# Moving shared-expert work, weight casts and start-up loads in an eight-core macaron block

## The edit

The shared units of the first FFN no longer run beside normalization and router. One unit instead of two follows each routing item (31 up to the last routing item, then one behind it), the last 48 stay beside the combination, and the other 176 run between expert tiles, where 80 ran before. The casts were 3 at the start, 5 in the first FFN, and 24 in attention: 6 each ahead of keys, values and queries, and 6 at the end. They become 9 beside the first routing, 7 ahead of keys, 4 ahead of values and 12 beside the second routing; a new wait of GpSimd (CASTS) holds the 9 and the 12 until the top 8 of all tokens are found. SyncE issues the constants ahead of x, GpSimd issues the first shared blocks only after x has landed, and three memsets go from DVE to GpSimd.

```diff
--- before.py
+++ after.py
@@ -37,8 +37,6 @@
 NSW = 4
 NCG = 10
 
-CASTS_AFTER = {7: 5}
-
 
 C_I192, C_I64, C_KV, C_TOKV, C_IOP, C_AP4, C_F32 = 0, 192, 256, 272, 288, 289, 293
 C_ID, C_LTRI, C_ONE, C_128, C_SU, C_TU, C_BF = 0, 128, 256, 384, 512, 576, 640
@@ -89,10 +87,7 @@
             gb = u[1] * 16 + b + NSW
             if gb < 16 * (u[1] + 1):
                 pending.extend(sw(gb))
-        for it in pending[:2]:
-            plan.append(it)
-            if it[2] == 3:
-                cast(CASTS_AFTER.get(it[1], 0))
+        plan.extend(pending[:2])
         del pending[:2]
 
     def cast(n):
@@ -111,13 +106,10 @@
             plan.append(("LNS", 0, g))
             plan.extend(("LNA", 0, t) for t in range(4 * g, 4 * g + 4))
             plan.append(("LOG", f, g))
-            for u in rest[:8]:
-                unit(u)
             plan.append(("TOP", f, g))
-            for u in rest[8:16]:
-                unit(u)
-            rest = rest[16:]
-        per = 2
+        plan.append(("CASTS", f))
+        cast(9 if f == 0 else 12)
+        per = 1 if f == 0 else 2
         for it in route(f):
             plan.append(it)
             for u in rest[:per]:
@@ -162,14 +154,14 @@
                 plan.extend(("LNA", 1, t) for t in range(4 * g, 4 * g + 4))
 
     def attention():
-        cast(6)
+        cast(7)
         for t in range(NT + 1):
             if t < NT:
                 plan.append(("K", t))
             if t >= 1:
                 plan.append(("KL", t - 1))
         plan.append(("WQ",))
-        cast(6)
+        cast(4)
         plan.append(("KLE",))
         for t in range(NT + 2):
             if t < NT:
@@ -198,12 +189,10 @@
                     plan.append(("LOG", 1, g))
                     plan.append(("TOP", 1, g))
         plan.extend(sw(18, 19))
-        cast(6)
 
     plan.append(("LOAD",))
+    plan.append(("XIN",))
     plan.extend(sw(*range(NSW)))
-    plan.append(("XIN",))
-    cast(3)
     ffn(0)
     attention()
     ffn(1)
@@ -326,7 +315,7 @@
     d_y = [sem(f"d_y{i}") for i in range(2)]
     d_cg = [sem(f"d_cg{k}") for k in range(NCG)]
     d_wk, d_wv, d_wq, d_out = sem("d_wk"), sem("d_wv"), sem("d_wq"), sem("d_out")
-    dve_ms = sem("dve_ms")
+    dve_ms, pool_ms = sem("dve_ms"), sem("pool_ms")
     pe_tr, act_tr = sem("pe_tr"), sem("act_tr")
     pe_log, pe_cnt, pe_end, pe_v, pe_w, pe_inv = (sem(f"pe_{n}") for n in ("log", "cnt", "end", "v", "w", "inv"))
     pe_s1, pe_s2, pe_m1, pe_m2 = (sem(f"pe_{n}") for n in ("s1", "s2", "m1", "m2"))
@@ -376,13 +365,12 @@
             for it in plan:
                 k = it[0]
                 if k == "LOAD":
+                    for dst, src in ((cbf, cbf_in), (cf16, cf16_in), (cf32, cf32_in), (b1, b1_in), (sb1, sb1_in)):
+                        e.dma_start(out=dst[:, :], in_=src).then_inc(d_cst, 16)
                     xs = x_in.rearrange("(t p) d -> p t d", p=128)
                     for g in range(4):
                         e.dma_start(out=r3(x_sb[:, g * 4096:(g + 1) * 4096], D),
                                     in_=xs[:, g * 4:g * 4 + 4, :]).then_inc(d_x[g], 16)
-                        if g == 0:
-                            for dst, src in ((cbf, cbf_in), (cf16, cf16_in), (cf32, cf32_in), (b1, b1_in), (sb1, sb1_in)):
-                                e.dma_start(out=dst[:, :], in_=src).then_inc(d_cst, 16)
                 elif k == "LNA" and it[1] != 1:
                     a = it[1] * NT + it[2]
                     e.wait_ge(dve_u, a + 1)
@@ -406,6 +394,9 @@
                 if k == "LOAD":
                     for dst, src in ((wr, wr_in), (rb, rb_in), (b2x, b2x_in), (bqkv, bqkv_in)):
                         e.dma_start(out=dst[:, :], in_=src).then_inc(d_cw, 16)
+                    e.memset(view(W1O, 16384), 0.0).then_inc(pool_ms, 1)
+                    e.memset(view(0, 14336), 0.0).then_inc(pool_ms, 1)
+                    e.memset(view(SWO + 32768, 8192), 0.0).then_inc(pool_ms, 1)
                 elif k == "SW":
                     gb, q = it[1:]
                     f, b = gb // 16, gb % 16
@@ -426,6 +417,8 @@
                 elif k == "XIN":
                     for g in range(4):
                         e.wait_ge(d_x[g], 16)
+                elif k == "CASTS":
+                    e.wait_ge(dve_top, 4 * it[1] + 4)
                 elif k == "CAST":
                     r = it[1] * 256
                     e.dma_start(out=wbf[r:r + 256, :], in_=w_in[r:r + 256, :]).then_inc(d_cast, 16)
@@ -434,7 +427,7 @@
                     n = f * NTL + j
                     if j == 0:
                         e.wait_ge(dve_tidx, f + 1)
-                        e.wait_ge(dve_ms, 3)
+                        e.wait_ge(pool_ms, 3)
                         for i in range(3):
                             e.wait_ge(d_u[i], 16 * sum(1 for a in range(2 * NT * f, 2 * NT * f + NT) if a % 3 == i)
                                       + (16 * sum(1 for a in range(NT) if a % 3 == i) if f else 0))
@@ -588,7 +581,7 @@
                     if c == 3:
                         t = tc * 4 + ts
                         e.wait_ge(act_tr, tr["CWT", f, 1])
-                        e.wait_ge(dve_ms, 4 + f)
+                        e.wait_ge(dve_ms, 1 + f)
                         mm(o, cwT[0:66, t * 128:t * 128 + 128], b2x[:, dc * 512:dc * 512 + 512], True, False)
                     for hk in range(8):
                         gb = f * 16 + c * 4 + 2 + hk // 4
@@ -805,12 +798,7 @@
             e.wait_ge(d_cst, 16 * 5)
             for it in plan:
                 k = it[0]
-                if k == "LOAD":
-                    e.memset(view(0, 14336), 0.0).then_inc(dve_ms, 1)
-                    e.memset(view(W1O, 16384), 0.0).then_inc(dve_ms, 1)
-                    e.memset(view(SWO + 32768, 8192), 0.0).then_inc(dve_ms, 1)
-                    e.wait_ge(dve_ms, 3)
-                elif k == "LNS":
+                if k == "LNS":
                     ln, g = it[1:]
                     if ln == 0:
                         e.wait_ge(d_x[g], 16)
@@ -838,6 +826,8 @@
                 elif k == "LNA":
                     ln, t = it[1:]
                     a = ln * NT + t
+                    if a == 0:
+                        e.wait_ge(pool_ms, 3)
                     if a >= 3:
                         lp, tp = (a - 3) // NT, (a - 3) % NT
                         e.wait_ge(pe_tr, tr["LNA", lp, tp])
```

## What the kernel has to compute

```python
# x: (8, 2048, 1024), one sequence per core
x = x + 0.5 * ffn(layernorm(x))
x = x + attn(layernorm(x))
x = x + 0.5 * ffn(layernorm(x))          # the same weights as the first

def ffn(x):       # 64 routed experts, top 8, hidden 256; 2 shared, hidden 2048
    probs = softmax(x @ router_w + router_b)
    tw, ti = top_k(probs, 8); tw = tw / sum(tw)
    routed = sum_e cw[e] * (silu(x @ w1[e] + b1[e]) @ w2[e] + b2[e])   # cw[e] = tw where ti == e, else 0
    shared = sum_s silu(x @ sw1[s] + sb1[s]) @ sw2[s] + sb2[s]
    return routed + shared

def attn(x):      # 64 landmarks
    q, k = softmax(x @ Wq + bq), softmax(x @ Wk + bk)      # over channels
    v = x @ Wv + bv
    kl = k.reshape(64, 32, 1024).mean(1)
    return (q @ kl.T) @ ((kl @ k.T) @ (k * v))
```

## Where the time went without the edit

| | |
|---|---|
| median of 3 executions | 3623.38 us (3593.42 to 3729.21) |
| the profiled execution's own time | 3594.51 us |
| span in the profile, slowest core | 3593.0 us (cores 3500.3 to 3593.0) |
| PE busy | 2346.0 us (65%) |
| DVE busy | 1381.1 us (38%) |
| ACT busy | 978.7 us (27%) |
| POOL busy | 1192.8 us (33%) |
| chain that ended last | DMA 37%, PE 35%, DVE 10%, issue 9% |
| of it, stores of y | 21% |

### Its profile

How to read it: one execution, slowest core, us unless ns; L and a number is a source line. 1 busy time by engine, 2 the same in 40 slices (tenths; PEclk the granted TensorE clock), 3 DMA queues, 4 the chain that set the end, 5 groups by cost and what they waited for, 6 DMA issues and landing times.

```text
span 3593.0 us, 51850 instructions; the slowest of 8 cores (3500.3 to 3593.0 us)
## 1 busy us (share of the span) xinstructions
PE 2346.0 (65%) x17456; PEld 1367.3 (38%) x17734; DVE 1381.1 (38%) x1953; ACT 978.7 (27%) x1689; POOL 1192.8 (33%) x1191
## 2 busy tenths in 40 slices
PE   2577655667777667654269524566788889888551
PEld 1233323444444445322124212333455556555220
DVE  3326421223232223488422313353233334333677
ACT  1221212233333333211112212121344444444110
POOL 1000023334444444465200000001444555444675
PEclk9789877888898888887599756788999999999885
DMA  9319269998888988899979985903888887798899
GB/s 196 60 37 122 30 131 211 213 226 203 212 216 208 211 202 216 227 286 264 199 87 115 120 109 68 120 0 62 260 272 266 252 246 259 230 268 247 252 317 303
DMA packets 209096, 675.63 MB, mean 188 GB/s; under 512 B 66346, under 2 KB 66922, under 8 KB 189648
## 3 DMA queue, kind: packets, MB, share of 16 engines
q0 software_dynamic: 144160, 446.19, 62.0%
q1 hardware_dynamic: 64688, 226.11, 16.5%
HBM read 1058.68 MB, written 284.16 MB: 374 GB/s over the span
## 4 chain that ended last, share of the span: by engine, by line
DMA 37%; PE 35%; DVE 10%; issue 9%; ACT 3%; POOL 3%; another core or an unknown queue 2%; DVEq 0%; SPq 0%; ACTq 0%; POOLq 0%
PE p L492 32%; DMA y_dram<-arena 21%; DMA arena<-y_dram,sidx 6%; DMA arena<-w,widx 4%; PE p L506 3%; DMA u_dram<-arena 3%; DVE arena L979 3%; DMA arena<-u_dram,tidx 2%; POOL arena L467 2%; DVE st L823 2%; DMA arena<-wbf,widx 1%; DVE x_sb L988 1%; DVE arena L955 1%; ACT arena L756 1%
## 5 line engine op out<-in xcount | busy, mean ns | idle before, releaser
L492 PE MATMUL p<-arena 128*128 128x128 bf16 (+5 forms) x10223 | 1368.6, 291 | 555.9 <-DVE arena L979 186.2
L492 PEld LDWEIGHTS p<-arena 128*128 128x128 bf16 (+2 forms) x10392 | 806.0, 104 | 1117.2 <-issue 756.4
L979 DVE COPY arena<-p 128x512 f32<-128x512 f32 x764 | 494.2, 685 | 1058.1 <-DMA y_dram<-arena 681.0
L506 PE MATMUL p<-cbf_sb,arena 128*128 128x128 bf16 x3440 | 306.7, 241 | 444.1 <-DVE arena L847 360.1
L756 ACT ACTIVATE arena<-p,b1sel 128x128 bf16<-128x128 f32 x764 | 239.4, 364 | 1033.5 <-PE p L492 1029.4
L443 POOL DMA_INDIRECT arena<-u_dram,tidx x382 | 383.4, 1004 | 404.9 <-PE p L506 282.2
L492 PE MATMUL p<-uT,arena 128*128 128x512 bf16 x1969 | 487.1, 399 | 10.8 <-issue 3.8
L506 PEld LDWEIGHTS p<-cbf_sb,arena 128*128 128x128 bf16 x3440 | 245.4, 109 | 464.4 <-issue 463.8
L748 ACT COPY arena<-p 128x1024 bf16<-128x1024 bf16 x382 | 386.7, 1012 | 80.2 <-PE p L506 79.4
L425 POOL DMA_DIRECT2D arena<-sw x128 | 71.1, 580 | 1003.1 <-PE p L492 1003.0
L467 POOL DMA_INDIRECT arena<-y_dram,sidx x256 | 339.0, 1324 | 189.7 <-DVE x_sb L988 75.1
(11 more groups left out here) (104 smaller groups left out, 732.8 us busy)
## 6 DMA issues: line engine op xcount, KB each, us to landing
y_dram<-arena SPq DMA_DIRECT2D x382, 512.0 KB
wbf<-w POOLq DMA_DIRECT2D x32, 2048.0 KB, 80.7
arena<-sw POOLq DMA_DIRECT2D x128, 256.0 KB, 9.7
x_sb<-x SPq DMA_DIRECT2D x4, 2048.0 KB, 37.9
u_dram<-arena SPq DMA_DIRECT2D x32, 256.0 KB, 8.3
out<-x_sb SPq DMA_DIRECT2D x16, 512.0 KB, 7.9
arena<-u_dram,tidx POOLq DMA_INDIRECT x382
arena<-y_dram,sidx POOLq DMA_INDIRECT x256, 13.5
```

What stands on the lines that cost most here:

```text
L492: return e.matmul(out=out, lhsT=lhsT, rhs=rhs, start=start, stop=stop, skip_group_check=True)
L506: ins = e.transpose(out=dst[:, dk * 128:dk * 128 + 128], in_=src[:, dk * n:dk * n + n], identity=idn)
L979: e.tensor_copy(out=yt[n % 2][:, dc * 512:dc * 512 + 512], in_=p01[:, dc * 512:dc * 512 + 512]).then_inc(dve_y, 1)
```

## Timing with the edit

The kernel now needs 5.2% less time.

The changed kernel took 3424.91 us as a median, against 3629.44 us for the kernel before in the same sets of executions: a ratio of 0.9484, 95% interval 0.942 to 0.9547. It is faster by about 190 us; 3380 had been forecast, with 3280 to 3500 as range. The ratio compares only executions in which no group of cores ran slowed, so it is not the quotient of the two medians (0.944).

A forecast was written before the change was run, and what follows sets the result against it. The prediction took order and DMA, not TensorE, to bound the kernel around the change. Terms of -220 front, +80 tile loop, -100 query stage and +10 second routing sum to -230, from 3594 (median 3623) to about 3380 us, range 3280 to 3500.

The forecast's parts named there:

- normalization alone: Before the first expert tile: without shared units, a chain of short DVE, PE and ACT steps, ending near 155 us.
- Halving the units beside routing: First routing: keeps about 100 us of DVE work and half its units, taking about 140 instead of 197 us.
- The gain at the front: Up to the first expert tile: product near 570 us before, first weights near 350 after, 220 us gained.
- The nine casts: Beside the first routing: start with it, about 17 us per 2 MB cast, ending near 310 us.
- The tile loop: Between expert tiles: 96 more units add about 200 us of PE work, much filling idle time; 80 us given back.
- The forecast's 70 us: Between expert tiles: eight more shared weight blocks, half a cast each, add about 70 us of transfers.
- The query stage: Attention's queries: 120 us of waits for stores of u that queue with casts; without casts there, 100 us gained.
- Twelve casts beside the second routing: Second routing: the casts need about 200 us and fit into its 225; 10 us lost.
- The strongest case against it: Second routing's casts at half rate delay weights 180 us, first tile loop stretches 300; about 3700 us; slower overall 0.03.

## Review

### Why the prediction was right, and where a term was off

**What made the kernel faster.** Two things of about equal weight, and a smaller one. Shared units left the normalization stretch: with the 64 of them put back, and their weight blocks issued in time, the kernel took 0.9711 of the time of before, against 0.9484 with the whole change, so they are worth about 80 us. The float32 to bfloat16 casts left the query stage of attention: moved alone, in the kernel before, they gave a ratio of 0.9803 (0.976 to 0.9846), about 70 us, and put back alone they cost about 88 us. Each figure that compares two ratios is good to some 45 us either way; in the traces, keys start 57 us later with the units put back, and the casts show as 64 to 73 us (attention up to the second indices 89 or 80 us, of which the second FFN gives back 25 or 7). Loading constants first and clearing buffers on GpSimd brought the first store of y 23 us forward; what of it reached the end was not shown. By the ratios the two main parts add up to 150 to 168 us of the 190 measured. The three casts that had run beside normalization are no part of it: with the 64 units back and no cast there the stretch took 229 us, and 225 in the kernel before, with them.

**Units in the front cost their full time.** The prediction said that normalization alone would be a chain of short DVE, PE and ACT steps. Without units it takes 115 us with PE busy for 28, and with the 64 units 229 us: 114 us more, 1.8 us for each unit, which is nearly all of its PE time (120 us more for the 64). Right, and the stretch was even shorter than forecast (it ended at 132 us, 155 had been forecast).

**Halving the units beside routing gave little.** The prediction took routing from 197 to about 140 us, 57 us less. Counted from the end of normalization to the indices, it went from 207 us (269 to 476) to 176 (132 to 308), 31 us less. The trace of core 0 suggests three reasons, of which none was tested alone. DVE's steps of finding slots, 24 of 1.22 us in a row, hardly wait for units. Each of the 16 inversion steps takes DVE, ACT and PE in turn, so that a unit less saves at most its own 2 us there. And the units left ran slower: TensorE's granted clock, which goes between 1.2 and 2.4 GHz, averaged 0.80 of the full clock over the stretch instead of 0.90, with PE busy 61% of it instead of 71%. The units' matmuls took 520 and 460 ns instead of 421 and 407, an estimated 19 us for the 247 of them; with two units per item put back they took 439 and 424 ns at 0.87. Before (269 to 476 us) and after (132 to 310 us):

```profile
269.00:476.00 207.00, 147.34 (x785) 71.53 (x798) 102.23 (x106) 41.94 (x51) 9.49 (x19) 0.90 0.58 71
L492 PE MATMUL p<-arena 128*128 128x512 bf16 x238 | 63.2, 421 | 6.5 <-DVE x_sb L970 3.6 <-ACT arena L741 2.4 <-issue 0.2
L492 PE MATMUL p<-uT,arena 128*128 128x512 bf16 x244 | 61.2, 407 | 0.7 <-DVE arena L955 0.2 <-issue 0.2
...
L485 PE MATMUL p<-arena 128*128 128x512 bf16 x125 | 44.4, 520 | 13.1 <-DVE x_sb L960 11.3 <-ACT arena L734 1.0 <-issue 0.8
L485 PE MATMUL p<-uT,arena 128*128 128x512 bf16 x122 | 37.3, 460 | 1.0 <-issue 0.9
```

With two units per item put back the indices came 34 us later, and the tile loop was 21 to 33 us shorter for it; the ratio was 0.9504 against 0.9484. Moving these units was worth nothing that could be measured.

**The gain at the front was 169 us, not 220.** This is the step that missed most. The prediction read 570 us as the first tile's product, behind the indices, five casts and weights. Both halves of that reading were wrong. In the trace the first tile's y was stored at 498.6 us already; the wait that ended near 570 was for a later tile's weights. And the five casts had been issued at 271.7 us, beside routing, and were over by about 380: from 390 to 420 us the DMA share was 0.00. From the kernel before, a store, a piece of its last chain, the issue of the casts, and the window behind them:

```profile
L394 SPq DMA_DIRECT2D y_dram<-arena x382: 319/320/323, 498.6 to 3339.6; - x191
...
529.65 40.02 DMA arena<-w,widx
...
271.66 2.57 POOL L431 DMA_DIRECT2D wbf<-w  x5
...
390.00:420.00 30.00, 15.96 (x71) 7.83 (x72) 14.61 (x15) 3.61 (x4) 0.00 (x0) 0.89 0.00 1
```

So the first expert tiles of the kernel before had begun by 499 us, not 570, and the second FFN's ran to its last store at 3340, not 3225. Counted at the first store of y, the front went from 503 to 333 us as a mean of the cores. The nine casts did end where they had been put, near 308 us: DMA ran at a share near 1 from 132 us on and moved 105 to 113 GB/s, 19 us for a cast, not 17, so they ended together with the indices and held up little.

**The tile loop gave back 46 us, not 80.** The prediction said that much of the moved work would fill idle time of PE. The loop's length as a mean of the eight cores, from the first store of y to the last weight gather, by the number of shared units in it, from all eight kernels:

| units between tiles | loop, us | which kernel |
|---|---|---|
| 80 | 972 | before |
| 80 | 956 | before, with only the casts' places changed |
| 112 | 974 | 64 units back beside normalization |
| 112 | 977 | the same, blocks ahead of the casts |
| 144 | 985 | two units per routing item |
| 176 | 1006 | casts back in attention |
| 176 | 1007 | start-up put back |
| 176 | 1018 | the change |

Loops of the same content differ by up to 16 us, so the steps are rough. The 96 units would take about 190 us of PE time, and cost 46, or 34 to 62 by the choice of rows. The first 64 cost 13 to 29 us, at most a quarter of their PE time; the last 32 cost 21 to 33 us, a third to a half of theirs. So the idle time was being used up: PE on core 0 was busy 68% of the loop before and 78% after. The forecast's 70 us were for eight more weight blocks in the loop; there were six and a half more (48 loads of 256 KB instead of 22). They didn't show as such: with two and a half more blocks than before, at 112 units, the loop took 974 and 977 us, 2 to 21 us more than with 80 units.

Part of the good total is luck. The front was forecast 51 us too well and the loop 34 us too badly, and the two errors cancelled: up to the last weight gather 140 us had been forecast, and 123 were measured.

**The query stage gained nearly what was forecast, by the mechanism named.** The prediction took 100 us off because stores of u would no longer wait beside casts. On core 0 the waits for stores of u fell from 120.5 to 3.2 us, a store landing after 2.0 us instead of 33.7; over the cores they fell from 91 to 3 us, so the 120 that the prediction started from was the longest of the eight. Attention up to the second indices was 109 us shorter on core 0, 81 on the mean of all. With the casts put back in attention, and nothing else changed, the waits were back at a mean of 100 us and that part was 89 us longer. Stores and casts were issued on different queues, SyncE's and GpSimd's. The Trainium skill, "DMA: Bandwidth & Descriptors", section "Queues, rings and completion order", says that an engine takes turns between its queues packet by packet. The trace agrees in that a store beside casts, at 33.7 us, did not take the 94.5 us that the casts took from issue to landing; it still took 17 times as long as alone.

**Twelve casts beside the second routing almost fit.** The prediction gave them 200 of 225 us, with 10 us lost. Routing itself didn't get longer (212 us before, 214 after). But the casts ended some 20 us after the indices on core 0, where the first weight gather was held for 11.1 us and PE for 36.9 us by the first token gather:

```profile
POOL arena L449 <- DMA wbf<-w: 11.1, 1, 11.1
...
PE p L499 <- DMA arena<-u_dram,tidx: 36.9, 1, 36.9
```

In the kernel before the longest such wait of core 0 at this place was 7.1 us. From the indices to the last weight gather the second FFN was 27 us longer over the cores (30 on core 0); the five other kernels with the same twelve casts there were 7 to 19 us longer, around the 10 that had been forecast. It is the smaller part of what the queries won.

**The strongest case against it did not come, but was near.** The prediction feared twelve casts at half rate that hold back the second FFN's weights by 180 us, with a tile loop 300 us longer, and put that at 3700 us; its own terms add up to at least 3750. The casts took about 19.5 us each instead of 17, and the loop grew by 46. What casts can hold back showed in a kernel that had all of the change but the removal of 64 units beside normalization: a shared weight block stood behind the nine casts, PE did nothing for 157 us, and the kernel took 1.011 of the time of before. With the blocks ahead of the casts it took 0.9711. So nine casts right behind the top 8 do no harm only where the units beside routing need no block that is issued behind them.

Not settled: what the start-up alone is worth. The kernel with the old start-up had a ratio 0.013 above the changed one (48 us), where the trace has 23 us at the first store and 8 at the second indices; the two intervals, 0.9552 to 0.9683 and 0.942 to 0.9547, are too wide to say.

### What to carry to other kernels

Move filler work out of stretches where short steps of several engines alternate, since it costs its full time there, and into loops that wait for DMA; stop when its idle time is nearly used up, as here the last 32 of 96 units cost about as much as the 64 before them. Put bulk DMA where no small transfer is on the chain, and issue whatever the next stage needs ahead of it in the same queue. When an item is the start of a stage in a forecast, find the stage's first store or first product by its own line, not by the end of the longest wait near it.

### What the runs showed of the hardware

Memsets cost nearly the same on GpSimd as on DVE here: 128x7168, 128x8192 and 128x4096 bfloat16 elements took 6.03, 6.88 and 3.47 us on DVE before, and on GpSimd after:

```profile
4.02 6.96 POOL L397 MEMSET arena<- 128x8192 bf16 x1
10.88 6.11 POOL L398 MEMSET arena<- 128x7168 bf16 x1
16.89 3.55 POOL L399 MEMSET arena<- 128x4096 bf16 x1
```

On GpSimd they ran while x was still landing, and were done at 20.4 us, before the first normalized tile at 24.5 us.
